# Attention and feed-forward in one kernel: both score halves, then eight transposes, then a whole side job in each unit

**Profiler page.** How to read it: one execution, slowest core, us unless ns; L and a number is a source line. 1 busy time by engine, 2 the same in 40 slices (tenths; PEclk the granted TensorE clock), 3 DMA queues, 4 the chain that set the end, 5 groups by cost and what they waited for, 6 DMA issues and landing times.

```text
span 1307.5 us, 30455 instructions
## 1 busy us (share of the span) xinstructions
PE 1200.7 (92%) x11434; PEld 943.2 (72%) x11434; DVE 1005.9 (77%) x1857; ACT 1015.3 (78%) x2009; POOL 977.1 (75%) x649
## 2 busy tenths in 40 slices
PE   9699899899989999778999999999999999999798
PEld 7477687789767777556777777777777777777543
DVE  2478687887979889676888888888888888888433
ACT  3478687877878878787988988989989889899231
POOL 1388687767878878797888888888888888887122
PEclk9799899999989999899999999999999999999899
DMA  8668869676694875935261707161717172421200
GB/s 257 180 207 227 245 185 255 198 195 181 192 259 159 240 223 176 304 85 131 67 142 52 184 18 179 58 162 50 176 44 162 46 164 73 120 67 46 86 1 33
DMA packets 134178, 190.50 MB, mean 146 GB/s; under 512 B 14096, under 2 KB 74512, under 8 KB 133648
## 3 DMA queue, kind: packets, MB, share of 16 engines
q1 hardware_dynamic: 134032, 188.55, 53.0%
HBM read 133.83 MB, written 54.66 MB: 144 GB/s over the span
## 4 chain that ended last, share of the span: by engine, by line
PE 44%; DVE 17%; issue 12%; DMA 10%; ACT 9%; SPq 6%; POOL 1%; ACTq 0%; DVEq 0%; POOLq 0%
PE psum L433 9%; DVE nmax L805 9%; PE psum L420 9%; PE psum L477 8%; DMA k_st<-qk_parts 7%; PE psum L446 6%; SPq L1200 4%; PE psum L527 4%; ACT mixT L639 3%; PE psum L581 3%; ACT e L631 3%; PE psum L502 2%; DMA qk_parts<-p_out_hi 2%; PE psum L591 1%; DVE f_half_gate L891 1%
## 5 line engine op out<-in xcount | busy, mean ns | idle before, releaser
L805 DVE TENSOR_REDUCE nmax<-psum 128x1 f32<-128x1024 f32 x512 | 623.6, 1218 | 123.9 <-PE psum L433 121.8
L631 ACT ACTIVATE e<-psum,nmax 128x1024 f32<-128x1024 f32 x512 | 574.0, 1121 | 184.5 <-DVE nmax L805 180.4
L1082 POOL TENSOR_TENSOR e<-e 128x1024 f32<-128x1024 f32 x254 | 604.0, 2378 | 21.1
L1079 POOL TENSOR_SCALAR e<-e,coef 128x1024 f32<-128x1024 f32 x254 | 285.3, 1123 | 208.3 <-DVE coef L816 207.3
L433 PE MATMUL psum<-k_st,q_st 96*128 96x512 f32 x1024 | 369.0, 442 | 61.5 <-DMA k_st<-qk_parts 27.3
L446 PE MATMUL psum<-ident,e 128*128 128x128 f32 x2048 | 313.3, 275 | 0.6 <-ACT mixT L639 0.6
L639 ACT ACTIVATE mixT<-psum 128x512 f32<-128x512 f32 x512 | 307.0, 600 | 4.8 <-PE psum L446 4.8
L446 PEld LDWEIGHTS psum<-ident,e 128*128 128x128 f32 x2048 | 248.8, 142 | 84.6 <-issue 23.4
L433 PEld LDWEIGHTS psum<-k_st,q_st 96*128 96x128 f32 x1024 | 168.2, 192 | 118.1 <-ACT e L631 38.9
L477 PE MATMUL psum<-mixT,v_st 128*32 128x128 f32 x4096 | 126.7, 276 | 2.5
L477 PEld LDWEIGHTS psum<-mixT,v_st 128*32 128x32 f32 x4096 | 109.3, 111 | 15.4 <-DVE f_g_lo L901 8.1
(11 more groups left out here) (109 smaller groups left out, 1265.8 us busy)
## 6 DMA issues: line engine op xcount, KB each, us to landing
k_st<-qk_parts SPq DMA_DIRECT2D x192, 256.0 KB, 6.2
q_st<-qk_parts SPq DMA_DIRECT2D x180, 128.0 KB, 4.6
q_raw<-in_wff SPq DMA_DIRECT2D x48, 352.0 KB, 4.0
qk_parts<-p_out_lo SPq DMA_DIRECT2D x64, 256.0 KB, 3.7
qk_parts<-p_out_hi SPq DMA_DIRECT2D x64, 256.0 KB, 4.0
p_w_raw<-in_w SPq DMA_DIRECT2D x40, 256.0 KB, 4.4
v_st<-v_rows SPq DMA_DIRECT2D x16, 512.0 KB, 4.1
w_ternary<-q_tern SPq DMA_DIRECT2D x24, 176.0 KB, 4.4
```

Source lines behind the costliest of these rows:

```text
L631: nc.scalar.activation(e[:, n % E_RING, a, :], score_bank[a].rearrange("p b k -> p (b k)"), ACT.Exp, bias=nmax[:, a, n % 2:n % 2 + 1], acc ...
L805: nc.vector.tensor_reduce(nmax[:, a, n % 2:n % 2 + 1], score_bank[a], axis=AX.XY, op=ALU.max, negate=True).then_inc(maxed[a], 1)
L1079: nc.gpsimd.tensor_scalar(e[:, n % E_RING, 1, :], e[:, n % E_RING, 1, :], coef[:, n % SUMS:n % SUMS + 1], 1.0, ALU.mult, ALU.mult).then_in ...
L1082: nc.gpsimd.tensor_tensor(e[:, n % E_RING, 0, :], e[:, n % E_RING, 0, :], e[:, n % E_RING, 1, :], ALU.add).then_inc(blended_pool, 1)
```

**Old kernel.**

| | before |
|---|---|
| time, median of 3 (range) | 1306.84 us (1306.53 to 1309.8) |
| the profiled execution: its own time, its span | 1309.25 us, 1307.5 us |
| PE / PEld busy | 1200.7 / 943.2 us (92% / 72%) |
| VectorE / ScalarE / GpSimd busy | 1005.9 / 1015.3 / 977.1 us (77% / 78% / 75%) |
| maxima of score halves (L805) | 512, 1218 ns each |
| exponentials (L631) | 512, 1121 ns each |
| copies of transposed blocks (L639) | 512, 600 ns each |
| chain that ended last | PE 44%, DVE 17%, issue 12%, DMA 10%, ACT 9% |
| granted TensorE clock, share of full | 0.975 |

**Task.**

```python
B, S, D, H = 2, 1024, 512, 16                      # head size 32
attn1 = softmax(q1 @ k1.T / sqrt(32)); attn2 = softmax(q2 @ k2.T / sqrt(32))
out = (attn1 - lam * attn2) @ v                    # per head, then @ o_w.T
x = layernorm(x + out)
g = silu(x @ w1q.T) * (x @ w3q.T)                  # ternary weights, hidden size 1365
x = layernorm(x + g @ w2q.T)
```

**Modification.** In each unit TensorE now does the scores of both halves, then all eight transposes of unit u-3 into two adjoining banks, and then the whole of side job u. (Before, the second half of job u-1 stood behind half 0, and the first half of job u behind half 1.) VectorE takes both maxima, and only then does what stood between them, `gate_lo` and `take_o_lo` of slot u-2 among it. ScalarE takes from the side bank, does both exponentials, and then copies the eight blocks in one instruction. The feed-forward tiles start eight slots earlier (`TILE0`). At the start the first stack of q and k is loaded for two heads at a time, with a semaphore for each pair. In the tail the hidden layer's first three chunks are done for three of the four token tiles before the fourth is ready, hidden banks are three pairs, and the first two residuals move into the last units.

```diff
-TILE0 = 112
+TILE0 = 104
...
-    def flip(pe, n, t):
-        if t == 0:
-            if blended_by_vector(n):
...
-        for c in range(4):
-            last = nc.tensor.transpose(flip_bank[t][:, c * P:(c + 1) * P],
-                                       e[:, n % E_RING, 0, (4 * t + c) * P:(4 * t + c + 1) * P], ident[:])
-        last.then_inc(flipped[t], 1)
+    def flip(pe, n):
...
+        if n:
+            pe.wait_ge(evacuated, n)
+        for c in range(SC):
+            last = nc.tensor.transpose(flip_bank[:, c // 4, c % 4 * P:(c % 4 + 1) * P], e[:, n % E_RING, 0, c * P:(c + 1) * P], ident[:])
+        last.then_inc(flipped, 1)
...
         for u in range(END):
-            for a in range(2):
-                if u < UNITS:
+            if u < UNITS:
+                for a in range(2):
                     scores(pe, u, a)
-                if 0 <= u - LAG < UNITS:
-                    flip(pe, u - LAG, a)
-                side_job(pe, u - 1 + a, 1 - a)
+            if 0 <= u - LAG < UNITS:
+                flip(pe, u - LAG)
+            for part_ in range(2):
+                side_job(pe, u, part_)
...
+        last_flip(pe, 2)
         last_project(pe, 3)
-        last_flip(pe, 2)
+        last_hidden(pe, 0, l_early)
         last_flip(pe, 3)
-        for f in range(FC):
-            last_hidden(pe, f)
+        last_hidden(pe, 1, l_early)
+        last_hidden(pe, 2, l_early)
+        for f in range(3):
+            last_hidden(pe, f, l_late)
+        for f in range(3, FC):
+            last_hidden(pe, f, slice(0, QB))
...
-    def evacuate(act, n, t):
-        if n >= T_RING and t == 0:
+    def evacuate(act, n):
+        if n >= T_RING:
             act.wait_ge(pv_done, (n - T_RING) // G + 1)
-        act.wait_ge(flipped[t], n + 1)
-        nc.scalar.activation(mixT[:, n % T_RING, 4 * t:4 * t + 4, :], flip_bank[t].rearrange("p (c q) -> p c q", q=P),
-                             ACT.Copy).then_inc(evacuated[t], 1)
+        act.wait_ge(flipped, n + 1)
+        nc.scalar.activation(mixT[:, n % T_RING, :, :], flip_bank.rearrange("p t (c q) -> p (t c) q", q=P), ACT.Copy).then_inc(evacuated, 1)
...
-            for a in range(2):
-                if u < UNITS:
+            scalar_take(act, u - 1)
+            if u < UNITS:
+                for a in range(2):
                     exponentials(act, u, a)
-                if 0 <= u - LAG < UNITS:
-                    evacuate(act, u - LAG, a)
-                if a == 0:
-                    scalar_take(act, u - 1)
+            if 0 <= u - LAG < UNITS:
+                evacuate(act, u - LAG)
...
         for u in range(END):
-            for a in range(2):
-                if u < UNITS:
+            if u < UNITS:
+                for a in range(2):
                     maximum(dve, u, a)
-                if a == 0:
-                    between_halves(dve, u)
-                    if u - 2 in SLOT and SLOT[u - 2][0] == "hidden":
-                        gate_lo(dve, u - 2, *SLOT[u - 2][1:])
-                    if u - 2 in SLOT and SLOT[u - 2][0] == "pv":
-                        take_o_lo(dve, SLOT[u - 2][1])
-                    if 1 <= u <= UNITS:
-                        invert(dve, u - 1)
-                        if u % G == 0:
-                            replicate(dve, u // G - 1)
+            pair_work(dve, u)
+            if u - 2 in SLOT and SLOT[u - 2][0] == "hidden":
+                gate_lo(dve, u - 2, *SLOT[u - 2][1:])
+            if u - 2 in SLOT and SLOT[u - 2][0] == "pv":
+                take_o_lo(dve, SLOT[u - 2][1])
+            if 1 <= u <= UNITS:
+                invert(dve, u - 1)
+                if u % G == 0:
+                    replicate(dve, u // G - 1)
...
-        for p in range(HEAD_JOBS):
+        for p in range(6):
             store_job(sp, p)
-            if 1 <= p <= 6:
-                load_first_stack(sp, p - 1)
+            if p:
+                load_first_stack(sp, p - 1, 0)
+        load_first_stack(sp, 5, 0)
+        for p in range(6):
+            load_first_stack(sp, p, 1)
+            if p in (0, 3):
+                store_job(sp, 6 + p // 3)
```

More of the change, by code:

```diff
@@ L274, in main_block @@
     score_bank = [psum[:, 2 * a:2 * a + 2, :] for a in range(2)]
-    flip_bank = [psum[:, 4 + t, :] for t in range(2)]
+    flip_bank = psum[:, 4:6, :]
     pv_bank = psum[:, SIDE + 1, 0:P]
@@ L286, in main_block @@
     exped = [sem(f"a_exped{a}") for a in range(2)]
-    flipped = [sem(f"a_flipped{t}") for t in range(2)]
-    evacuated = [sem(f"a_evacuated{t}") for t in range(2)]
+    flipped = sem("a_flipped")
+    evacuated = sem("a_evacuated")
     o_stored = [sem(f"a_o_stored{i}") for i in range(2)]
@@ L303, in main_block @@
     o_lo_ok = sem("a_o_lo_ok")
-    stack0_in = [sem(f"a_stack0_in{a}") for a in range(2)]
+    stack0_in = [[sem(f"a_stack0_in{a}{k}") for k in range(2)] for a in range(2)]
     lam_in = sem("a_lam_in")
@@ L374, in main_block @@
     l_flip_bank = [4, 5]
-    l_hidden_banks = [(6, 7), (2, 3)]
-    l_down_bank = [0, 1, 4, 5]
+    l_hidden_banks = [(6, 7), (0, 1), (2, 3)]
+    l_early = slice(0, (QT - 1) * P)
+    l_late = slice((QT - 1) * P, QB)
+    l_down_bank = [4, 5, 2, 3]
     def gate_width(g):
@@ L425, in scores @@
         i, q, h = n // STEP, n // G % QT, n % G
-        if n == 0:
-            pe.wait_ge(stack0_in[a], 144)
+        if n in (0, 2):
+            pe.wait_ge(stack0_in[a][n // 2], 144)
         elif i and q == 0 and a == 0:
@@ L435, in scores @@
         last.then_inc(scored[a], 1)
-    def flip(pe, n, t):
-        if t == 0:
-            if blended_by_vector(n):
-                pe.wait_ge(blended_dve, n + 1 - POOL_UNITS[n + 1])
-            else:
-                pe.wait_ge(blended_pool, POOL_UNITS[n + 1])
-        if n:
-            pe.wait_ge(evacuated[t], n)
-        for c in range(4):
-            last = nc.tensor.transpose(flip_bank[t][:, c * P:(c + 1) * P],
-                                       e[:, n % E_RING, 0, (4 * t + c) * P:(4 * t + c + 1) * P], ident[:])
-        last.then_inc(flipped[t], 1)
+    def flip(pe, n):
+        if blended_by_vector(n):
+            pe.wait_ge(blended_dve, n + 1 - POOL_UNITS[n + 1])
+        else:
+            pe.wait_ge(blended_pool, POOL_UNITS[n + 1])
+        if n:
+            pe.wait_ge(evacuated, n)
+        for c in range(SC):
+            last = nc.tensor.transpose(flip_bank[:, c // 4, c % 4 * P:(c % 4 + 1) * P], e[:, n % E_RING, 0, c * P:(c + 1) * P], ident[:])
+        last.then_inc(flipped, 1)
     def wait_for_bank(pe, s):
@@ L471, in values @@
         if part_ == 0:
-            for t in range(2):
-                pe.wait_ge(evacuated[t], G * (qn + 1))
+            pe.wait_ge(evacuated, G * (qn + 1))
             pe.wait_ge(v_in, 16 * (qn // QT + 1))
@@ L559, in last_flip @@
     def last_flip(pe, tt):
-        pe.wait_ge(evacuated[tt % 2], UNITS)
+        pe.wait_ge(evacuated, UNITS)
         if tt >= 2:
@@ L566, in last_flip, with last_hidden @@
         last.then_inc(l_flipped, 1)
-    def last_hidden(pe, f):
-        if f == 0:
+    def last_hidden(pe, f, tokens):
+        if tokens == l_late:
             pe.wait_ge(l_y_lo_ok, QT)
[L571 to L574, removed]
+        elif tokens == l_early:
+            pe.wait_ge(l_y_lo_ok, QT - 1)
+            if f == 0:
+                pe.wait_ge(step[1], 2 * NTILE)
+                pe.wait_ge(o_lo_ok, NQ)
+            else:
+                pe.wait_ge(l_step, 3 if f == 1 else 2 * QT - 1)
         else:
-            pe.wait_ge(l_gate_ok, f - 1)
+            pe.wait_ge(l_gate_ok, f - 2)
         for m in range(2):
@@ L580, in last_hidden @@
                 for c in range(KC):
-                    last = nc.tensor.matmul(psum[:, l_hidden_banks[f % 2][m], :], ffn.w13[:, m, c, f * P:(f + 1) * P], yp[:, c, :],
-                                            start=k == 0, stop=k == 2 * KC - 1)
+                    last = nc.tensor.matmul(psum[:, l_hidden_banks[f % 3][m], tokens], ffn.w13[:, m, c, f * P:(f + 1) * P],
+                                            yp[:, c, tokens], start=k == 0, stop=k == 2 * KC - 1)
                     k += 1
-            last.then_inc(l_hidden, 1)
+            if tokens != l_early:
+                last.then_inc(l_hidden, 1)
     def last_down(pe, tt):
@@ L629, in exponentials @@
         if n >= E_RING and a == 0:
-            act.wait_ge(flipped[1], n - E_RING + 1)
+            act.wait_ge(flipped, n - E_RING + 1)
         nc.scalar.activation(e[:, n % E_RING, a, :], score_bank[a].rearrange("p b k -> p (b k)"), ACT.Exp,
@@ L748, in last_tanh @@
             act.wait_ge(l_gate_half, f - 1)
-        nc.scalar.activation(tail.th[:, f % 2, :], psum[:, l_hidden_banks[f % 2][0], :], ACT.Tanh, scale=facs[:, 0:1]).then_inc(l_tanhed, 1)
+        nc.scalar.activation(tail.th[:, f % 2, :], psum[:, l_hidden_banks[f % 3][0], :], ACT.Tanh, scale=facs[:, 0:1]).then_inc(l_tanhed, 1)
     def last_gate_hi(act, f):
@@ L990, in last_gate @@
             dve.wait_ge(l_g_lo_ok, f - 1)
```

(42 more changed lines are left out.)

**Effect.** Change in run time: +11.6%.

| | before | after |
|---|---|---|
| time, median | 1308.32 us | 1461.87 us (1455.81 to 1464.0) |
| ratio to before, 95% interval | | 1.1163, 1.114 to 1.1187 |
| the profiled execution: its own time, its span | 1309.25 us, 1307.5 us | 1464.0 us, 1462.2 us |
| PE / VectorE / ScalarE busy | 1200.7 / 1005.9 / 1015.3 us | 1215.5 / 985.6 / 1007.8 us |
| granted TensorE clock, share of full | 0.975 | 0.968 |

What follows compares the result with a forecast made beforehand. It took side jobs waiting for VectorE's bank-freeing step behind both maxima, ahead of the next scores, as the bound: 1306.8 + 125 + 30 - 15 = 1447 us, set to 1440 for overlapping waits, range 1385 to 1480.

Steps and rivals of the forecast that it cites:

- nine of a tile's twelve feed-forward slots: Feed-forward stage: nine of twelve slots wait for VectorE's bank-freeing step behind both maxima; the other three stay at about 4.1 us.
- A unit with a hidden job: Feed-forward stage: scores, two maxima, low half, hops and two halves of a hidden job, together 5.5 us.
- a unit on average: Feed-forward stage: mean unit about 5.1 us, against 4.26 us before the change.
- the ring: Feed-forward unit's loop: scores 0.74, two maxima 2.44, low half 0.41, hops 0.1, two job halves about 0.92 each; 5.5 us.
- The projections: Projection stage: one slot in four waits some 1.3 us for the freeing step; 25 slots, 30 us more.
- The ends and the merged copy: Tail, start and copies: down matmuls leave the tail, hidden work starts early, stack loads by halves, one copy replaces two; 15 us less.
- The other side: Whole kernel: waits mostly fall where PE would idle for nearly full ScalarE anyway, giving 1290 us; chance of faster 0.04.
- the feed-forward's: Feed-forward stage: mean unit about 5.1 us against 4.26, over some 150 units, 125 us more.
- The 7 us taken off the sum of 1447 us: Whole kernel: some new waits overlap with ScalarE's and DMA waits already there, so 1440 us instead of 1447.

**Why the prediction was right.**

The main cause of the 153.6 us is one of order. A side job of TensorE needs a bank that VectorE frees with its low half (the rest that ScalarE's rounded high half leaves, of the hidden layer or of the attention output). In the kernel after, VectorE does that step behind both maxima of a unit, and TensorE does its whole side job, in that bank, ahead of the next scores. With these two small steps put back between the maxima, and nothing else touched, the kernel took 1336.96 us instead of 1461.87; with them put behind both maxima in the kernel before, and nothing else touched, that took 1434.49 instead of 1310.86.

Point by point:

- It was forecast that nine of a tile's twelve feed-forward slots would wait for the low half. That was right: TensorE waited 106 times, 133.7 us in all, from 600 to 1340 us. By kind these are 60 hidden jobs, 24 products with v, 11 down jobs and 11 out projections, so five, two, one and one to a tile. One wait is 1.26 us, one maximum and a little more. TensorE cannot use the wait for the next scores, since they stand behind the job in its program. The Trainium skill ("TensorE: Matmul & The Clock Gate", section "Step-by-step: what each phase is for") says that matmuls stay in program order and only weight loads are pulled ahead. The trace agrees on the order of the matmuls: the scores of the next unit started at 910.87, behind the job that had stood 1.44 us.
- A unit with a hidden job was put at 5.5 us and a unit on average at 5.1, which gave 125 us more. Two such units, from the scores at 896.13 to those at 901.38 and 906.50 us, took 5.25 and 5.12 us, and the windows give 5.04 us on average against 4.26 before. From unit 104, where the tiles' slots now begin (before, at 112), to the last unit the loss is 114.8 us. So the ring was right and its sum some 0.3 us too long; the two maxima, put at 2.44 us, let the low half start 2.27 us after they did (907.25 to 909.52).
- The projections were mis-sized, and this term of the sum is the step that failed. 30 us were forecast, from one slot in four waiting 1.3 us. The windows give 5.56 us a unit for 5.03, and unit 104 starts 50.7 us later. One slot in four did wait, 17 times from 100 to 500 us, but only six of these waits were of 1.3 us. The other eleven were of 2.15 to 3.93 us: ahead of nine of them VectorE did a step of the ternary weights (0.93 to 1.39 us) between the maxima and the low half, ahead of one a step on x of 2.07 us, and ahead of one two steps on the scales, 3.33 us together, that held up the maxima. All 17 came to 36.2 us. And the granted clock from 100 to 500 us was 0.94 for 0.98 before. The term had neither VectorE's other work nor the clock.
- The ends and the merged copy were put at 15 us less. From the start of the last unit's first maximum to the end it is 92.9 us (1462.2 - 1369.3) for 103.6 (1307.5 - 1203.9), 10.7 us less. At the start the first maximum comes 4.9 us earlier (35.07 for 39.98 us), but both kernels have begun 11 maxima by 70 us, so nothing of it is left. The copy of eight blocks takes 1.017 us and two copies of four take 2 x 0.600 us, so ScalarE saves 0.18 us a unit. No run has the wide copy alone, so whether that saved any time is open.
- The other side, that the waits would fall where TensorE idled for ScalarE anyway, did not happen: in the kernel before TensorE waited only 9.5 us for exponentials from 600 to 1190 us, so there was little idle time to hide in.
- The forecast of 1440 us was 22 us low. In the two traces the loss is 50.7 us up to unit 104, 114.8 us from there to the last unit and 10.7 us back at the end, 154.7 us in all. So the projections' term was 21 us too small and the feed-forward's 10 us too large, and these two misses partly cancel. The 7 us taken off the sum of 1447 us, for waits that would overlap with others, had no row behind them.

The starts of the first maximum of unit 104 and of the two maxima of the last unit, each first in the kernel before (L805) and then in the kernel after (L812):

```profile
560.72 1.23 DVE L805 TENSOR_REDUCE nmax<-psum 128x1 f32<-128x1024 f32 x1 [1.76 <-PE psum L433]
1203.88 1.22 DVE L805 TENSOR_REDUCE nmax<-psum 128x1 f32<-128x1024 f32 x1
...
611.40 1.22 DVE L812 TENSOR_REDUCE nmax<-psum 128x1 f32<-128x1024 f32 x1 [2.67 <-PE psum L434]
1369.34 2.42 DVE L812 TENSOR_REDUCE nmax<-psum 128x1 f32<-128x1024 f32 x2 [0.61 <-PE psum L434]
```

What stays open: with the two steps between the maxima the kernel is still 26 us above the one before, though its ends are shorter. Its trace says where: unit 97 starts as before (529.88 for 529.11), unit 116 is 19.1 us late, the last unit 39.3 us, and the end gives 10 back. So about half of the loss arises where the feed-forward now starts earlier: from 500 to 600 us there are 37 maxima for 47, at a granted clock of 0.85 for 0.95. The other half is spread over the 139 units behind that. There TensorE waits 23.4 us for the one wide copy out of the transposes' banks (600 to 1280 us). How much belongs to the wide copy, to the earlier start or to the job in one piece was not tried.

**What to carry to other kernels.**

When work is gathered into blocks on in-order engines, look for every small step that frees a buffer and ask what now stands ahead of it, and what of the next round stands behind the one who waits: add that ring up from the durations before making the blocks. Here, in a kernel of 1311 us, a step of 0.3 to 0.4 us moved behind one more instruction of 1.22 us cost 124 us; the slower kernel's engines had nearly the same busy time. Look also at what else of that engine's work now stands ahead of the step: in the projections such work made eleven of 17 waits longer than the other six. Moving it as early as it goes isn't right either: placed ahead of both maxima, it made VectorE wait for ScalarE's high half of the same bank, and the kernel took 1410.98 us; with ScalarE's high half moved up as well, ahead of the wide copy, it took 1327.48.

**What the runs showed of the hardware.**

TensorE's clock fell after some of the long waits, in the midst of dense work. In the kernel after TensorE stood 2.61 us until 313.95, with scores and transposes ahead of that; the 32 matmuls of the next projection then took 5.42 us, and the same 32 took 3.74 us in the next slot. The windows (length, busy time of PE, PEld, DVE, ACT and POOL, granted clock, DMA share, GB/s) show the clock:

```profile
311.00:314.00 3.00, 0.39 (x5) 0.15 (x2) 2.97 (x6) 2.71 (x5) 1.95 (x1) 0.98 0.97 224
314.00:319.00 5.00, 5.00 (x31) 5.00 (x32) 0.49 (x2) 0.55 (x1) 3.47 (x2) 0.67 0.85 232
319.00:330.00 11.00, 10.71 (x130) 9.34 (x129) 7.12 (x12) 7.50 (x13) 4.95 (x4) 1.00 0.30 94
```

A mean of 0.67 over 5 us of unbroken work is part at 1.2 GHz and part at 2.4. Here the job behind the wait took 1.7 us longer.

The length of the wait does not decide it by itself. Two waits of 2.17 us, until 246.77 and 429.19, were followed by 5 us at 1.00 and at 0.66:

```profile
246.77:251.77 5.00, 5.00 (x40) 4.77 (x41) 1.15 (x4) 1.42 (x4) 3.47 (x2) 1.00 0.38 86
429.19:434.19 5.00, 5.00 (x15) 3.96 (x16) 0.77 (x3) 1.40 (x4) 3.50 (x2) 0.66 0.59 182
```

Of the eleven waits of 2.15 to 3.93 us for the low half from 100 to 500 us, seven were followed by 5 us at a mean of 0.50 to 0.69 and four by 5 us at 1.00. Behind the six waits of 1.3 us it was 1.00, and in the feed-forward stage, with waits of up to 1.4 us, the granted clock from 900 to 1000 us is 1.00.

The Trainium skill ("TensorE: Matmul & The Clock Gate", section "Loop structure matters more than you think") says that the loop nest decides whether matmuls stay at the full clock. Here TensorE's own loop was the same in the kernel after and in the one with the two small steps back between the maxima, and the granted clock from 100 to 500 us was 0.94 in the one and 0.99 in the other: what differed was how long TensorE waited for VectorE.
